# Spreading the second layer's expert coefficients by repeated DRAM reads instead of by a ones-matrix on TensorE

## What was changed

For the second layer the route stage transposes the float32 coefficients (16 transposes into PSUM), ScalarE copies them to SBUF as 64 rows, and the sync queue writes them to DRAM. In the expert stage the sync queue reads, for each block, two rows of 512 coefficients back, each repeated over 64 partitions, into one of four buffers (256 KB a block) that lie in the space of the attention's Qs. VectorE's second multiplication takes its coefficients from this buffer in SBUF and not from PSUM. The coefficients' split into two float16 parts and the 128 coefficient matmuls are gone from this layer. The other layers stay as they are.

```diff
--- before.py
+++ after.py
@@ -154,7 +154,12 @@
         scrQ = nc.dram_tensor("scrQ", [4, 32, 4, T], F16, kind="Internal").ap()
         scrK = nc.dram_tensor("scrK", [4, 32, 4, T], F16, kind="Internal").ap()
 
+        scrC = nc.dram_tensor("scrC", [64, T], F32, kind="Internal").ap()
+        crows = xn[0:64, :].rearrange("p (c k) -> p c k", c=NC)
+        cwide = Qs[:].rearrange("p b a t -> p (b a t)").bitcast(F32).rearrange("p (k c) -> p k c", k=4)
+
         wsem = [sem(f"experts_loaded{l}") for l in range(4)]
+        s_coef = sem("coefs_written")
         s_out = sem("s_out")
         st = dict(locals())
         sem = StageSemaphores(nc)
@@ -926,11 +931,19 @@
 
     xh = st["xh"]
     s_xh = sem(f"r{l}_x_first")
+    s_copied = sem(f"r{l}_rows_copied")
 
     def wide(v, e=E):
         return bc(v.rearrange("p (t o) -> p t o", o=1), [P, NT, e])
 
     with nc.Block() as block:
+        @block.sync
+        def _(sp):
+            if l == 1:
+                for c in range(NC):
+                    sp.wait_ge(s_copied, c + 1)
+                    sp.dma_start(st["scrC"][:, c * CH:(c + 1) * CH], st["crows"][:, c, :]).then_inc(st["s_coef"], 16)
+
         @block.tensor
         def _(pe):
             if not own:
@@ -942,6 +955,12 @@
                                 start=True, stop=True)
             ins.then_inc(s_l, 1)
             pe.wait_ge(s_c, 1)
+            if l == 1:
+                for t in range(NT):
+                    ins = pe.transpose(ps[0:E, 2 + t // 4, t % 4 * P:(t % 4 + 1) * P], Bf[:, t, :], st["ident"][:])
+                    if t % 4 == 3:
+                        ins.then_inc(s_t, 1)
+                return
             turned = ps[:, 2:4, :].rearrange("p b c -> p (b c)").bitcast(F16)
             for t in range(NT):
                 ins = pe.transpose(turned[0:2 * E, t * P:(t + 1) * P], coef[:, t, 0:2 * E], st["identh"][:])
@@ -974,6 +993,11 @@
             else:
                 act.wait_ge(s_d, 1)
                 act.activation(Bf, Bf, ACT.Exp).then_inc(s_a, 1)
+            if l == 1:
+                for c in range(NC):
+                    act.wait_ge(s_t, c + 1)
+                    act.copy(st["crows"][:, c, :], ps[0:E, 2 + c, :]).then_inc(s_copied, 1)
+                return
             act.wait_ge(s_t, 1)
             turned = ps[:, 2:4, :].rearrange("p b c -> p (b c)").bitcast(F16)
             act.copy(st["coefT"][0:2 * E, :], turned[0:2 * E, :])
@@ -1074,6 +1098,9 @@
                 dve.tensor_tensor(Bf, Bf, wide(s1), ALU.mult)
                 dve.drain()
 
+            if l == 1:
+                dve.sem_inc(s_c, 1)
+                return
             dve.tensor_copy(coef[:, :, 0:E], Bf)
             dve.drain()
             dve.tensor_tensor(coef[:, :, E:2 * E], Bf, coef[:, :, 0:E], ALU.subtract).then_inc(s_c, 1)
@@ -1167,6 +1194,8 @@
         sem(f"e{l}_{k}") for k in ("up", "activated", "weighed", "first_part", "second_part", "down"))
     copied, turned, added = (sem(f"e{l}_{k}") for k in ("y_copied", "y_turned", "y_added"))
     GB, UB, CB, YB = 0, 2, 4, 6
+    cwide, scrC = st["cwide"], st["scrC"]
+    coefs_in = [sem(f"e{l}_coefs_in{k}") for k in range(4)] if gated else None
     g = st["gate"][:, 4 + l:5 + l]
     wparts = wf[:].bitcast(F16).rearrange("p (c two) -> p two c", two=2)
     PRODUCTS = ((0, 0), (0, 1), (1, 0))
@@ -1183,6 +1212,20 @@
                 body(it * 4 + (lead + k), lead + k)
 
     with nc.Block() as block:
+        @block.sync
+        def _(sp):
+            if not gated:
+                return
+            sp.wait_ge(st["s_coef"], 16 * NC)
+            for c in range(NC):
+                for j in range(N - 1):
+                    if 32 * c + j >= 4:
+                        sp.wait_ge(weighed, 2 + N * c + j - 2 if j >= 4 else 2 + N * c - 3 + j)
+                    for half in range(2):
+                        sp.dma_start(cwide[64 * half:64 * half + 64, j % 4, :],
+                                     scrC[2 * j + half, c * CH:(c + 1) * CH].partition_broadcast(64)).then_inc(
+                                         coefs_in[j % 4], 16)
+
         @block.gpsimd
         def _(pool):
             pool.sem_clear(ended)
@@ -1212,13 +1255,7 @@
                 if gated:
                     product(ps[:, UB + (m + r) % 2, :], 1, s, c)
                 ins = product(ps[:, GB + (m + r) % 2, :], 0, s, c)
-                if gated and isinstance(s, int) and s == 0:
-                    pass
-                elif gated:
-                    ins = pe.matmul(ps[:, CB + (m + r) % 2, :],
-                                    sel[0:2 * E, bass.ds(s * P + (SEL_OFF[l] - P), P)],
-                                    coefT[0:2 * E, c * CH:(c + 1) * CH], start=True, stop=True)
-                elif r % 2 == 0:
+                if not gated and r % 2 == 0:
                     at = s * (P // 2) + SEL_OFF[l]
                     ins = pe.matmul(ps[:, CB + (m + r) // 2 % 2, :], sel[0:2 * E, bass.ds(at, P)],
                                     coefT[0:2 * E, c * CH:(c + 1) * CH], start=True, stop=True)
@@ -1307,13 +1344,14 @@
             def weigh(c, s, r):
                 m = N * c
                 h0, h1 = hid[:, (m + r) % 2, 0, :], hid[:, (m + r) % 2, 1, :]
-                coef = ps[:, CB + (m + r) // per % 2, :]
+                coef = cwide[:, (r - 1) % 4, :] if gated else ps[:, CB + (m + r) // per % 2, :]
                 dve.wait_ge(acted, s + (m + 1))
                 dve.wait_ge(second, s + (m + 1))
                 if gated and isinstance(s, int) and s == 0:
                     dve.tensor_tensor(h1, h0, ps[:, UB + (m + r) % 2, :], ALU.mult).then_inc(weighed, 1)
                     return
                 if gated:
+                    dve.wait_ge(coefs_in[(r - 1) % 4], s * 8 + (32 * (8 * c + (r - 1) // 4 + 1) - 8 * r))
                     dve.tensor_tensor(h0, h0, ps[:, UB + (m + r) % 2, :], ALU.mult)
                     dve.drain()
                 dve.tensor_tensor(h1, h0, coef, ALU.mult).then_inc(weighed, 1)
```

## The program it belongs to

```python
topk_idx, topk_w = _route(x, router_w, e_bias)
coef = jnp.zeros((T, E), topk_w.dtype).at[jnp.arange(T)[:, None], topk_idx].add(topk_w)
g = jnp.einsum('th,ehi->tei', x, Wg)
u = jnp.einsum('th,ehi->tei', x, Wu)
h = jax.nn.silu(g) * u * coef[:, :, None]
moe_out = jnp.einsum('tei,eih->th', h, Wd)
shared = jax.nn.silu(x @ SWg) * (x @ SWu) @ SWd
return (moe_out + shared).reshape(orig_shape)
```

## Where the time went without the edit

| what | before |
|---|---|
| median of 3 runs | 1512.67 us (1511.77 to 1519.07) |
| the profiled execution | 1518.53 us |
| its span | 1516.5 us |
| PE busy | 1180.6 us (78%) |
| DVE busy | 918.3 us (61%) |
| ACT busy | 786.5 us (52%) |
| POOL busy | 555.1 us (37%) |
| L1218, the coefficient matmuls | 128, 48.5 us busy |
| L1194, GpSimd's subtractions, all three expert stages | 308, 356.9 us busy |

### Its profile

How to read it: one execution, slowest core, us unless ns; L and a number is a source line. 1 busy time by engine, 2 the same in 40 slices (tenths; PEclk the granted TensorE clock), 3 DMA queues, 4 the chain that set the end, 5 groups by cost and what they waited for, 6 DMA issues and landing times. The chain is left out here.

```text
span 1516.5 us, 34299 instructions
## 1 busy us (share of the span) xinstructions
PE 1180.6 (78%) x12142; PEld 595.2 (39%) x12142; DVE 918.3 (61%) x1687; ACT 786.5 (52%) x1459; POOL 555.1 (37%) x622
## 2 busy tenths in 40 slices
PE   3387767776299999999476669999867866776997
PEld 2255445554244444444222333333345542233332
DVE  3478637785746666666689634444657757883343
ACT  2156512664145545453168537777526623783675
POOL 2024101431135555554134127777401201211675
PEclk9679958898589999999679959999959976996899
DMA  8811004110000000000711000000141003100000
GB/s 258 303 31 32 3 1 141 32 32 2 0 0 0 1 0 1 0 0 0 237 30 30 2 1 0 0 1 0 50 148 45 18 31 112 44 16 1 0 0 28
DMA packets 74782, 61.83 MB, mean 41 GB/s; under 512 B 12330, under 2 KB 71906, under 8 KB 73378
## 3 DMA queue, kind: packets, MB, share of 16 engines
q1 hardware_dynamic: 73650, 47.86, 10.5%
q10 hardware_dynamic: 1008, 12.26, 2.1%
HBM read 41.68 MB, written 18.09 MB: 39 GB/s over the span
## 5 line engine op out<-in xcount | busy, mean ns | idle before, releaser
L1194 POOL TENSOR_TENSOR work<-work 128x512 f16<-128x512 f32 x308 | 356.9, 1159 | 279.2 <-ACT work L1281 279.2
L711 ACT ACTIVATE work<-ps 128x384 f32<-128x384 f32 (+1 forms) x640 | 306.8, 532 | 204.3 <-PE ps L569 145.4
L808 DVE TENSOR_REDUCE bmax<-ps 128x6 f32<-128x768 f32 (+1 forms) x320 | 337.2, 1063 | 120.5 <-PE ps L547 84.5
L1205 PE MATMUL ps<-ao,wf 128*128 128x512 f16 x1320 | 344.4, 387 | 10.5 <-DVEq L1302 7.0
L1319 DVE TENSOR_TENSOR work<-work,ps 128x512 f32<-128x512 f32 x304 | 209.1, 688 | 175.8 <-POOL work L1194 135.4
L1231 PE MATMUL ps<-work,wf 128*128 128x512 f16 x924 | 253.0, 383 | 4.2 <-POOL work L1194 4.2
L1205 PEld LDWEIGHTS ps<-ao,wf 128*128 (+1 forms) x1320 | 123.4, 99 | 180.7 <-issue 45.9
L1281 ACT CAST work<-work 128x512 f16<-128x512 f32 x308 | 187.6, 609 | 3.0 <-DVE work L1319 1.5
L846 POOL TENSOR_SCALAR mx<-bmax 128x16 f16<-128x16 f32 x80 | 24.9, 312 | 422.9 <-DVE bmax L814 249.6
L558 PE MATMUL ps<-Qs,Ks 32*128 32x256 f16 x640 | 96.9, 292 | 98.4 <-ACT work L711 66.7
L591 PE MATMUL ps<-work,V 128*9 128x256 f32 (+1 forms) x2560 | 160.1, 370 | 0.1
(11 more groups left out here) (159 smaller groups left out, 1467.1 us busy)
## 6 DMA issues: line engine op xcount, KB each, us to landing
Qs<-scrQ SPq DMA_DIRECT2D x40, 256.0 KB, 3.3
Ks<-scrK SPq DMA_DIRECT2D x40, 256.0 KB, 3.9
scrK<-work SPq DMA_DIRECT2D x60, 128.0 KB, 2.1
scrQ<-work SPq DMA_DIRECT2D x60, 128.0 KB, 2.7
Qs<-mxT SPq DMA_DIRECT2D x320, 1.0 KB
wf<-in_L_w ACTq DMA_DIRECT2D x2, 1792.0 KB, 9.2
wf<-in_L_wg ACTq DMA_DIRECT2D x1, 2112.0 KB, 7.9
wf<-in_L_wu ACTq DMA_DIRECT2D x1, 2112.0 KB, 12.8
```

The costliest lines, as they stand in the source:

```text
L711: act.activation(prob[:, g % 8, 0:W1], ps[:, 4 + g % 3, 0:W1], ACT.Exp, scale=float(att["dk"]) ** -0.5).then_inc(exped, 1)
L808: dve.tensor_reduce(bmax[:, n // 4 % 2, 2 * (n % 4):2 * (n % 4) + 2, 0:NB], ps[:, b0:b0 + 2, 0:W1].rearrange("p i (n w) -> p i n w", n=NB) ...
L1194: pool.tensor_tensor(hparts[:, (m + r) % 4, 1, :], hid[:, (m + r) % 2, 1, :], hparts[:, (m + r) % 4, 0, :], ALU.subtract).then_inc(second, 1)
L1205: ins = pe.matmul(out, weight_parts(which, wpart, j), xh[:, xpart, c * CH:(c + 1) * CH], start=(i == 0), stop=(i == 2))
```

## A guess before measuring

TensorE was taken to bound the expert stage before; after the change, exclusion at SBUF would lengthen each of 128 blocks by 0.24 to 0.39 us, +31 to +50 us, plus about 3 us once: 1552 us, range 1486 to 1580.

## Timing with the edit

Run time went up by 1.2%.

| | before | after |
|---|---|---|
| median of 20 runs | 1513.08 us (1507.05 to 1519.07) | 1531.34 us (1518.23 to 1539.78) |
| ratio to before | | 1.0115, 95% interval 1.0092 to 1.0138 |
| span of the profiled execution | 1516.5 us | 1531.7 us |
| PE busy | 1180.6 us | 1161.5 us |
| DVE busy | 918.3 us | 949.4 us |

The kernel became 1.2% slower, 18 us by the medians. TensorE is busy for 19 us less, while VectorE and GpSimd are each about 30 us busier, although neither got an instruction more.

What follows compares the result with a forecast made beforehand.

Steps and rivals of the forecast that it cites:

- TensorE bounds the stage, and one matmul of ten is worth 27 us: Expert stage: TensorE busy all 40 us; removing one of a block's ten matmuls saves 27 us if nothing else limits.
- The loop through TensorE, ScalarE and VectorE has only 0.25 us of slack: Expert stage, two-block loop of 4.32 us: VectorE's second multiplication ends 0.25 us before TensorE loads the next-but-one block's weights.
- The multiplication and GpSimd's subtraction exclude each other: Expert stage: VectorE's multiplication with two SBUF inputs cannot run beside GpSimd's SBUF-reading subtraction, so it starts 0.95 us late.
- The price of the exclusion: Expert stage: loop over two blocks takes 4.81 us, 2.4 to 2.55 us a block, +31 to +50 us on 128 blocks.
- the 3.86 us that the prediction gave the loop without a hold: Expert stage: two-block loop without the coefficient matmul and without exclusion, about 3.86 us, 1.93 us a block.
- The addition for the blocks in which GpSimd waits: Expert stage: where the order turns, GpSimd's 1.16 us and the chain behind it give up to 2.55 us a block.
- the lower case: Expert stage: low end of the exclusion's price, 2.4 us a block, 0.24 us on each of 128 blocks, +31 us.
- The reads hide behind the buffers: Expert stage: coefficient reads from DRAM, 3.3 us for 256 KB, hide behind buffers filled over three blocks ahead.
- The detour through DRAM costs about 3 us once: Coefficients' way through DRAM: a one-time cost of about 3 us, an estimate.
- The other side: Expert stage: both engines read side by side, TensorE keeps 1.94 us a block, kernel about 1488 us; faster given 0.2.

## Looking back

### Why the direction was right and the size too large

Main cause of the outcome: VectorE's multiplication by the coefficients now has both inputs in SBUF, and it and GpSimd's subtraction, which reads SBUF at the same time, hold each other up. Whichever starts second is held: the multiplication takes up to 1.49 us instead of 0.69, the subtraction up to 1.65 instead of 1.16. That lengthens the loop over two blocks, and a block of the expert stage takes 2.31 us instead of 2.16. With only the operand moved back to PSUM (the coefficients left out of the result) and all DRAM reads kept, the kernel took 1480.76 us (0.981 of before); with a fixed SBUF operand and no reads, 1528.15 us, against 1531.34 of the changed kernel; with the products reordered so that each instruction has one SBUF input, 1485.41 us (0.980 of before) with everything computed. Counted in this order, the missing matmuls give the stage 25 us and the hold costs it 43: 293.2 us before, 268.1 without the two-input instruction, 311.1 with it.

Point by point, the steps of the prediction:

- *TensorE bounds the stage, and one matmul of ten is worth 27 us.* Right where nothing else becomes the limit: the stage went from 293.2 to 268.1 us, -25 us, when the multiplication read PSUM again and the matmuls were gone. In the changed kernel they give less. With the SBUF operand the stage takes 325.0 us with the coefficient matmuls and 311.2 without, -13.8 us: TensorE, busy 35.56 of 40 us in the changed kernel, is no longer the limit, and one of them, 0.21 us, counts in each loop over two blocks.
- *The loop through TensorE, ScalarE and VectorE has only 0.25 us of slack.* Right, and it decides the sign. In the kernel before, with nothing changed but an SBUF operand, the multiplication was held for 0.80 us and the loop over two blocks grew by 0.52 us, from 4.32 to 4.84: the slack took 0.28 us.
- *The multiplication and GpSimd's subtraction exclude each other.* Right: all three kernels with the two-input instruction (the changed one, the one with no reads, the one before with an SBUF operand) show held multiplications and subtractions, and the kernels without it show none. The Trainium skill ("SBUF — State Buffer", Who interferes with whom) says that a DVE instruction with two SBUF inputs contends with a GpSimd instruction that reads SBUF and that the later one blocks. The traces agree with both: beside the same subtraction a multiplication with two SBUF inputs that starts second takes 1.27 to 1.49 us, one with one SBUF input 0.69 to 0.70 us. But not the whole instruction is held: it ends 0.54 us after the subtraction, less than the 0.69 us that it takes alone.
- *The price of the exclusion: 0.95 us in a loop over two blocks, and more where GpSimd waits, 2.4 to 2.55 us a block, +31 to +50 us.* This is the step that failed. The loop takes 4.63 us and not 4.81, the block 2.31 us, and the kernel became 18 us longer where 39 were forecast. One term was too large and another did not exist.
  - The held multiplication was taken to begin only when the subtraction had ended, and then to need its full 0.69 us. Measured, it ends 0.54 us after the subtraction (0.53 to 0.56 in all of them from 500 to 690 us), whether it started 0.21, 0.32 or 0.43 us after it (1.49, 1.38 and 1.27 us long, in the traces of three kernels). From the start of a block's SiLU, GpSimd's subtraction starts 1.18 us later, takes 1.16 us, and the multiplication ends 0.54 us behind it: 2.88 us, against 2.08 in the kernel before. So the hold costs the loop 0.80 us and not 0.95. With the 3.86 us that the prediction gave the loop without a hold that makes 4.66 us, close to the 4.63 measured. Over 64 loops the 0.15 us are 10 of the 21 us that the forecast had too much.
  - The addition for the blocks in which GpSimd waits, up to 2.55 us a block, was given with no working from a row, and it never came. In every second block the subtraction is held (1.59 to 1.65 us) and VectorE, which waits for it, starts on the next block about 0.2 us late, 0.25 us after the end of the SiLU instead of 0.04. But the multiplication there is held behind the next subtraction in any case, and ScalarE sets the start of that one: its cast starts 0.49 us after the SiLU's start, as it did before. The late start is absorbed, and the 8 us that this addition put on the 31 of the lower case fall away. It shortens the recorded duration of the held multiplication (1.27 instead of 1.49 us) and not the loop.
- *The reads hide behind the buffers.* Right: 3.1 us to landing, and with the multiplication reading PSUM, 132 GB/s of traffic and TensorE busy for 40.00 of 40 us stood side by side. The Trainium skill ("SBUF — State Buffer", 🔬 SBUF: two separate sides) says that engine and DMA ports are disjoint; the stage of 311.2 us without reads and 311.1 us with them agrees.
- *The detour through DRAM costs about 3 us once.* Wrong by a little, as it costs nothing that shows: from the last multiplication of the route stage to the first up matmul it took 5.63 us instead of 6.35. Gone from this stretch are the two VectorE instructions that split the coefficients (0.69 and 1.23 us) and a copy of 1.87 us on ScalarE; new are 16 float32 transposes (3.62 us) with four copies beside them. The first reads are issued at 418.00, beside the shared expert's block, which needs no coefficients.
- *The other side, 1488 us if both engines read side by side.* The price was about right (1480.76 and 1485.41 us measured without the two-input instruction), the condition did not hold.

### What to carry to other kernels

Before an operand moves from PSUM to SBUF, count the SBUF inputs of the VectorE instruction that reads it, and look at what GpSimd does at that moment; with two inputs, price the overlap, and first try to give each instruction one SBUF and one PSUM input, which here turned a loss of 1.2% into a gain of 2.0% (95% interval 1.5 to 2.6%). A hold of this kind stands in the durations of the held instruction and not in its waits: compare minimum, median and maximum of an instruction's group (691, 980 and 1494 ns here, where the kernel before had 686, 689 and 689). Work removed from the limiting engine is worth its full time only while that engine stays the limit: the coefficient matmuls gave 25 us in one case and 14 us in the other. The recorded duration of a held instruction is not the price of the hold: with a later start it went from 1.49 to 1.27 us here, while the time from the SiLU's start to its end stayed at 2.88 to 2.89 us. The price is what that time has grown by.

### What the runs showed of the hardware

A held multiplication ends 0.54 us after the subtraction ahead of it, though it takes 0.69 us alone; a held subtraction ends 1.01 to 1.02 us after the multiplication ahead of it, though it takes 1.16 us alone. The route stage of the changed kernel shows the same in instructions that were not changed. There an addition with two SBUF inputs happened to start while GpSimd's subtractions still ran:

```profile
383.90 4.49 POOL L978 TENSOR_TENSOR ao<-xnT,ao 128x512 f16<-128x512 f32 x4 [6.62 <-ACT ao L989]
387.81 1.65 DVE L1015 TENSOR_TENSOR work<-work,rows 128x1024 f32<-128x1024 f32 x1 [6.31 <-ACT work L992]
```

It took 1.65 us and ended 1.07 us after GpSimd (388.39). In the kernel before it started 2.18 us after GpSimd's end (389.61) and took 1.23 us:

```profile
385.12 4.49 POOL L959 TENSOR_TENSOR ao<-xnT,ao 128x512 f16<-128x512 f32 x4 [6.61 <-ACT ao L970]
391.79 1.23 DVE L991 TENSOR_TENSOR work<-work,rows 128x1024 f32<-128x1024 f32 x1 [9.05 <-ACT work L973]
```

A VectorE instruction that reads one input from SBUF and one from PSUM and writes PSUM took 0.70 us beside a subtraction of 1.16 us: it is not held. Behind the end of a held subtraction the multiplication by up starts mostly 0.21 us later in the changed kernel and 0.10 us later in the one without the reads and without VectorE's wait for them. That the wait takes the 0.1 us, though the read has landed, is likely but not shown, as no run takes out the wait alone; the stage is as long in both.
